# A graph layer on one Trainium2 core: the 128-wide second product as three f32r matmuls in place of one f32 matmul

## The chip, the core and the metric

The kernel runs on one core of one Trainium2 chip. The metric is the device time of one execution in microseconds. Before the change three runs took 735.31, 735.33 and 735.83 us.

## The reference

x is 8192 x 128, adj 8192 x 8192, W_agg 128 x 128 and w has 8192 entries, all float32.

```python
agg = relu(matmul(matmul(adj, x), W_agg))
s = sigmoid(w)[:, None]
layer = s * agg + (1.0 - s) * x
out = layernorm(x + layer)        # over the 128 features, eps 1e-5, no scale or shift
```

## The kernel before

**Tiling.** The rows of the output are cut into 16 blocks of 512. For block b the first product y^T = x^T adj_b^T (128 x 512, one PSUM bank) is summed over 64 chunks of 128 nodes. Four chunks make a group: one DMA of 1 MB from `adj_groups` into one of 8 slots of `adj_raw`. There are 256 groups, 16 for each block.

**Splitting.** The first product is made of f32r matmuls of 512 columns, with each operand split into a high part (rounded to f32r) and a low part (the rest): high x high, high x low, low x high. For a group, ScalarE writes `adj_high` (L235, one ACTIVATE over 2048 columns), VectorE subtracts it to get `adj_low` (L349), and TensorE does 4 x 3 matmuls (`multiply`, L493). `adj_high` and `adj_low` have 4 ring slots: ScalarE waits with group n until TensorE has used group n-4, and SP reloads a slot of `adj_raw` when VectorE has made the low part of the group 8 earlier. x is split in the same way into `x_high` (L257) and `x_low` (L363), 16 pieces of 512 columns, loaded by SP into `x_stage` (L200) with 4 slots.

**Order.** The first three blocks are woven: `ORDER` takes one group of each in turn, 48 in all, so that x can arrive along with them; x piece g is loaded and split just ahead of adj group 3g. After that the blocks follow one another, 16 groups each. All engines run the same order, each in its own program, joined by semaphores.

**The end of a block** is laid between the groups of a later block. `end_begins(b)` is the group at which it begins: four groups after the block's last one in the steady part, 12 groups apart for the first blocks (`SPACING`). `AT` says how many groups later each step comes, always ahead of that group's own split or matmuls on its engine:

```python
AT = Steps(copy=0, product=0, gate=4, mix=5, stats=6, root=8, invert=9, normalize=10, store=11)
```

Copy: ScalarE copies y from PSUM to `y_t` (L264). Product: TensorE makes `agg` = y W_agg, 4 tiles of 128 rows, each one f32 matmul with 128 columns (`second_product`, L472; the profile shows two records and two weight loads for each). Gate: ScalarE applies ReLU and the gate (L277). Mix: VectorE adds the weighted x (L374); `residual`, x put together again from its parts, comes from GpSimd (L541). Stats, root, invert: the row statistics, on VectorE and ScalarE. Normalize and store: ScalarE. For the last block nothing follows, and the same steps are done one after the other behind the last group (`LAST`), the copy of y in two halves so that TensorE can begin after the first, gate and mix tile by tile, the normalizing shared between ScalarE and VectorE.

Of the kernel before, what the change touches and what calls it, by code (L numbers as in the profile page):

```python
# [6 lines left out]
F32 = mybir.dt.float32  # L7
F32R = mybir.dt.float32r
ALU = mybir.AluOpType
ACT = mybir.ActivationFunctionType  # L10

P = 128
NODES = 8192
D = 128
# [3 lines left out]
BLOCKS = NODES // BLOCK  # L18
LAST = BLOCKS - 1
TILES = BLOCK // P  # L20
# [21 lines left out]
BANKS = 4  # L42


X_SLOTS = 4


Steps = namedtuple("Steps", "copy product gate mix stats root invert normalize store")
AT = Steps(copy=0, product=0, gate=4, mix=5, stats=6, root=8, invert=9, normalize=10, store=11)

SPACING = 12

# [15 lines left out]
def bank_of(b):  # L68
    return b % BANKS if b < STEADY - 1 else 2 + b % 2
# [20 lines left out]
def build(nc, adj_groups, x_rows, gate_w, w_agg, out_rows):  # L90
    with ExitStack() as ctx:  # L91
        def sbuf(name, shape, dtype=F32):
            return ctx.enter_context(nc.sbuf_tensor(name, shape, dtype))
# [4 lines left out]
        def semaphore(name):  # L98
            return ctx.enter_context(nc.semaphore(name))
# [9 lines left out]
        weights = sbuf("weights", [D, D])  # L109
        gate_logits = sbuf("gate_logits", [P, BLOCKS, TILES])  # L110
        gate = sbuf("gate", [P, BLOCKS, TILES])
        keep = sbuf("keep", [P, BLOCKS, TILES])

        y_t = sbuf("y_t", [D, TILES, P])


        rows = (sbuf("rows", [P, TILES, D]), x_stage[:, 0, :, :])
# [1 line left out]
        stats = sbuf("stats", [P, TILES, 6])  # L119
# [10 lines left out]
        product = sbuf("product", [P, TILES])  # L130
# [4 lines left out]
        y_acc = psum("y_acc", [D, BANKS, BLOCK])  # L135
# [17 lines left out]

        group_used = semaphore("group_used")

        y_copied = semaphore("y_copied")
        agg_ready = semaphore("agg_ready")
        gated_ready = semaphore("gated_ready")
        residual_ready = semaphore("residual_ready")
# [72 lines left out]
        def _(act):  # L232
# [24 lines left out]
                nc.scalar.activation(x_high[:, part, :], x_stage[:, n % X_SLOTS, :, :], ACT.Copy)\  # L257
                  .then_inc(x_high_ready, GROUP_CHUNKS)

            def copy_y(b, bank, first=0, end=TILES):  # L260


                act.wait_ge(group_used, groups_until(b))
                nc.scalar.activation(y_t[:, first:end, :].rearrange("d t p -> d (t p)"),  # L264
                                     y_acc[:, bank, first * P:end * P], ACT.Copy)\
                  .then_inc(y_copied, end - first)

            def gate_agg(b, parity, has_stored=True, tile_by_tile=False):
                if has_stored:
# [29 lines left out]
            def stream(s, ends, last=False):  # L299
                for g in range(GROUPS):  # L300
                    for b, parity, bank, begins in ends:
                        if g == begins + AT.copy:
                            copy_y(b, bank)
                        if g == begins + AT.gate:
                            gate_agg(b, parity, has_stored=not isinstance(b, int) or b >= 2)
                        if g == begins + AT.root:
                            root(b)
                        if g == begins + AT.normalize:
                            normalize(b, parity, TILES)
                        if g == begins + AT.store:  # L310
                            store(b, parity)
                    split_group(s, g, True, in_pieces=last and g >= GROUPS - RING,
                                early=last_piece_landed if last and g == GROUPS - 1 else None)
# [3 lines left out]
            for n, (b, g) in enumerate(ORDER[:WOVEN_GROUPS]):  # L317
                if b == 0:
                    split_x_high(g)
                split_group(n // GROUPS, n % GROUPS, n >= RING, in_pieces=n == 0,  # L320
                            early=first_piece_landed if n == 0 else None)
                if n == RING:
                    act.wait_ge(logits_landed, 16)
                    nc.scalar.activation(gate[:, :, :], gate_logits[:, :, :], ACT.Sigmoid)\
                      .then_inc(gate_ready, 1)
            act.wait_ge(eps_ready, 1)
            act.wait_ge(gate_ready, 1)

# [5 lines left out]
            stream(LAST - 1, ends_in(LAST - 1))  # L334
            stream(LAST, ends_in(LAST), last=True)

            copy_y(LAST, 3, 0, TILES // 2)
            copy_y(LAST, 3, TILES // 2, TILES)
            gate_agg(LAST, 1, tile_by_tile=True)
            root(LAST)  # L340
            normalize(LAST, 1, TILES // 2)
# [2 lines left out]
        def _(dve):  # L344
# [15 lines left out]
            def split_x_low(n):  # L360
                dve.wait_ge(x_high_ready, (n + 1) * GROUP_CHUNKS)
                part = slice(n * GROUP_CHUNKS, (n + 1) * GROUP_CHUNKS)
                nc.vector.tensor_tensor(x_low[:, part, :], x_stage[:, n % X_SLOTS, :, :],  # L363
                                        x_high[:, part, :].bitcast(F32), ALU.subtract)\
                  .then_inc(x_low_ready, GROUP_CHUNKS)

            def mix(b, parity, tile_by_tile=False):
                dve.wait_ge(residual_ready, b + 1)
# [58 lines left out]

            def stream(s, ends, last=False):
                for g in range(GROUPS):
                    for b, parity, _, begins in ends:  # L430
                        if g == begins + AT.mix:
                            mix(b, parity)
                        if g == begins + AT.stats:
                            moments(b, parity)
                        if g == begins + AT.invert:
                            invert(b)
                    split_group(s, g, in_pieces=last and g >= GROUPS - RING)

            nc.vector.memset(eps[:, :], EPS).then_inc(eps_ready, 1)
            for n, (b, g) in enumerate(ORDER[:WOVEN_GROUPS]):  # L440
                if b == 0:
# [3 lines left out]
            nc.vector.tensor_scalar(keep[:, :, :], gate[:, :, :], -1.0, 2.0,  # L445
                                    ALU.mult, ALU.add).then_inc(keep_ready, 1)
            dve.wait_ge(keep_ready, 1)
            for s in range(WOVEN, STEADY):
                stream(s, ends_in(s))
            with dve.Fori(STEADY // 2, BLOCKS // 2 - 1) as pair:  # L450
# [2 lines left out]
            stream(LAST - 1, ends_in(LAST - 1))  # L453
            stream(LAST, ends_in(LAST), last=True)

            mix(LAST, 1, tile_by_tile=True)
            moments(LAST, 1)
            invert(LAST)
# [8 lines left out]
        @block.tensor  # L467
        def _(pe):

            def second_product(first, end):  # L470
                for t in range(first, end):
                    nc.tensor.matmul(agg[:, t, 0:D], y_t[:, t, :], weights[:, :],  # L472
                                     start=True, stop=True).then_inc(agg_ready, 1)

            def end_block(b, has_before):
                pe.wait_ge(y_copied, TILES * (b + 1))
                if has_before:  # L480

                    pe.wait_ge(gated_ready, TILES * b)
                second_product(0, TILES)

            def multiply(s, g, chunk_group, bank):
                for c in range(GROUP_CHUNKS):
                    chunk = chunk_group * GROUP_CHUNKS + c
                    if c % EDGE == 0:
                        pe.wait_ge(low_ready, CHUNKS * s + GROUP_CHUNKS * g + c + EDGE)
                    part = slice(c * BLOCK, (c + 1) * BLOCK)  # L490
                    for n, (x_part, adj_part) in enumerate(
                            ((x_high, adj_high), (x_high, adj_low), (x_low, adj_high))):
                        last = nc.tensor.matmul(y_acc[:, bank, :], x_part[:, chunk, :],  # L493
                                                adj_part[:, g % RING, part],
                                                start=(chunk == 0 and n == 0),
                                                stop=(chunk == CHUNKS - 1 and n == 2))
                last.then_inc(group_used, 1)

            def stream(s, bank, ends):

                if isinstance(s, int):
                    before = [b for b in range(s) if bank_of(b) == bank]
                    if before:
                        pe.wait_ge(y_copied, TILES * (before[-1] + 1))
                else:
                    pe.wait_ge(y_copied, TILES * (s - 1))
                for g in range(GROUPS):
                    for b, _, _, begins in ends:
                        if g == begins + AT.product:
                            end_block(b, not isinstance(b, int) or b > 0)  # L510
                    multiply(s, g, g, bank)

            for n, (b, g) in enumerate(ORDER[:WOVEN_GROUPS]):
                if b == 0:
                    pe.wait_ge(x_low_ready, GROUP_CHUNKS * (g + 1))
                multiply(n // GROUPS, n % GROUPS, g, b)

            pe.wait_ge(weights_landed, 16)
            for s in range(WOVEN, STEADY):
                stream(s, bank_of(s), ends_in(s))  # L520
            with pe.Fori(STEADY // 2, BLOCKS // 2) as pair:
                stream(2 * pair, 2, [End(2 * pair - 1, 1, 3, RING)])
                stream(2 * pair + 1, 3, [End(2 * pair, 0, 2, RING)])

            pe.wait_ge(gated_ready, TILES * LAST)
            pe.wait_ge(y_copied, TILES * LAST + TILES // 2)
            second_product(0, TILES // 2)
            pe.wait_ge(y_copied, TILES * BLOCKS)
            second_product(TILES // 2, TILES)

        @block.gpsimd
        def _(pool):
# [37 lines left out]
```

## Time and profile before

| | |
|---|---|
| median of three runs | 735.33 us |
| the profiled execution: time, span | 735.47 us, 733.6 us |
| TensorE busy, records | 715.4 us (98%), 3200 |
| VectorE, ScalarE, GpSimd busy | 645.7 us (88%), 551.6 us (75%), 50.6 us (7%) |
| mean granted TensorE clock | 0.998 |
| read from HBM, written | 272.73 MB, 4.19 MB |

The span is from the first to the last instruction; the execution's time has 1.87 us more around it. Engines are PE (TensorE matmuls), PEld (its weight loads, which overlap matmuls), DVE (VectorE), ACT (ScalarE), POOL (GpSimd) and SP (SyncE, which issues loads). L472 is line 472 of the kernel. A matmul's record lasts from its start to its last result, so records of a dense stream overlap, and the time from one start to the next is the pace.

### The profile page before, as it was taken

Reading aid. Unit: us, or ns where it says so; the run is one execution under the profiler, and the core shown is the slowest. Engines: PE = TensorE matmul, PEld = TensorE weight load, DVE = VectorE, ACT = ScalarE, POOL = GpSimd, SP = SyncE. Lnnn points to the kernel's source line nnn. Section 1 sums busy time; section 2 is a strip of 40 time slices with the busy share of each in tenths; the row PEclk is TensorE's granted clock in tenths of the full one; section 3 lists DMA queues with packets and bytes.
Section 4 is the critical chain, followed back from the end, with each engine's and each line's share of the span. In section 5 each row is a group of like instructions: output and inputs, shape, how many; then the busy total and the mean of one; then the engine's idle time right before and its main releaser. Section 6 shows DMA issues by size and latency. Waiting matters only on the chain.

```text
span 733.6 us, 9503 instructions
## 1 busy us (share of the span) xinstructions
PE 715.4 (98%) x3200; PEld 591.9 (81%) x3200; DVE 645.7 (88%) x601; ACT 551.6 (75%) x440; POOL 50.6 (7%) x20
## 2 busy tenths in 40 slices
PE   5999999999999999999999999999999999999995
PEld 3778888788888888888888888888888888888884
DVE  4989999999999899999999989899898999889894
ACT  5877777878786877778777777777777776877772
POOL 0000000010101010110101010010101001010010
PEclk9999999999999999999999999999999999999999
DMA  8999999999999999999999999999999999999920
GB/s 356 417 419 418 419 417 420 422 420 421 420 422 406 396 365 402 367 411 362 404 359 396 377 399 372 421 350 401 377 374 419 347 407 373 382 402 358 414 98 15
DMA packets 42081, 277.37 MB, mean 378 GB/s; under 512 B 4800, under 2 KB 4928, under 8 KB 9536
## 3 DMA queue, kind: packets, MB, share of 16 engines
q1 hardware_dynamic: 39600, 272.91, 93.1%
q10 hardware_dynamic: 2448, 4.03, 1.5%
q8 instruction: 19, 0.31, 0.2%
q14 instruction: 14, 0.11, 0.1%
HBM read 272.73 MB, written 4.19 MB: 377 GB/s over the span
## 4 chain that ended last, share of the span: by engine, by line
PE 80%; DMA 14%; DVE 3%; ACT 2%; SPq 1%; issue 0%; ACTq 0%; DVEq 0%
PE y_acc L493 78%; DMA adj_raw<-adj_groups 14%; DVE adj_low L349 2%; PE agg L472 2%; ACT adj_high L235 2%; SPq L185 0%; SPq L200 0%; DVE x_stage L374 0%; DVE stats L383 0%; ACT x_stage L289 0%; SPq L191 0%; SPq L193 0%; ACT y_t L264 0%; ACTq L91 0%; ACT x_stage L277 0%
## 5 line engine op out<-in xcount | busy, mean ns | idle before, releaser
L349 DVE TENSOR_TENSOR adj_low<-adj_raw,adj_high 128x2048 fp32r<-128x2048 f32 (+1 forms) x261 | 579.9, 2252 | 67.7 <-ACT adj_high L235 66.8
L235 ACT ACTIVATE adj_high<-adj_raw 128x2048 fp32r<-128x2048 f32 (+1 forms) x261 | 488.3, 1883 | 140.8 <-PE y_acc L493 108.8
L493 PE MATMUL y_acc<-adj_high,x_high 128*128 128x512 f32 x1024 | 401.5, 392 | 9.8 <-DVE adj_low L349 9.8
L493 PE MATMUL y_acc<-adj_low,x_high 128*128 128x512 f32 x1024 | 399.4, 390 | 0.0
L493 PE MATMUL y_acc<-adj_high,x_low 128*128 128x512 f32 x1024 | 399.2, 390 | 0.0
L493 PEld LDWEIGHTS y_acc<-adj_high,x_high 128*128 128x128 f32 x1024 | 192.8, 188 | 52.2 <-issue 10.9
L493 PEld LDWEIGHTS y_acc<-adj_high,x_low 128*128 128x128 f32 x1024 | 192.8, 188 | 40.3
L493 PEld LDWEIGHTS y_acc<-adj_low,x_high 128*128 128x128 f32 x1024 | 192.8, 188 | 39.2
L541 POOL TENSOR_TENSOR residual<-x_high,x_low 128x512 f32<-128x512 f32 x16 | 50.4, 3152 | 652.2 <-DVE rows L374 275.3
L289 ACT ACTIVATE rows<-rows,shift,rstd 128x128 f32<-128x128 f32 x32 | 13.2, 484 | 12.7 <-DVE shift L424 12.7
L289 ACT ACTIVATE x_stage<-x_stage,shift,rstd 128x128 f32<-128x128 f32 x30 | 12.4, 484 | 12.5 <-DVE shift L424 12.5
L472 PEld LDWEIGHTS agg<-weights,y_t 128*128 128x128 f32 x128 | 16.6, 191 | 2.2 <-issue 1.0
L472 PE MATMUL agg<-weights,y_t 128*128 128x128 f32 x128 | 16.9, 275 | 0.6 <-ACT y_t L264 0.6
L363 DVE TENSOR_TENSOR x_low<-x_stage,x_high 128x512 fp32r<-128x512 f32 x16 | 11.0, 685 | 4.8 <-ACT x_high L257 4.8
L374 DVE SCALAR_TENSOR_TENSOR x_stage<-residual,keep,x_stage 128x128 f32<-128x128 f32 x32 | 9.1, 345 | 7.0 <-ACT x_stage L277 7.0
L264 ACT ACTIVATE y_t<-y_acc 128x512 f32<-128x512 f32 (+1 forms) x17 | 9.3, 551 | 7.3 <-PE y_acc L493 7.3
L257 ACT ACTIVATE x_high<-x_stage 128x512 fp32r<-128x512 f32 x16 | 9.8, 613 | 0.0
L277 ACT ACTIVATE x_stage<-agg,gate 128x128 f32<-128x128 f32 x32 | 9.0, 364 | 0.4 <-PE agg L472 0.4
L374 DVE SCALAR_TENSOR_TENSOR rows<-residual,keep,rows 128x128 f32<-128x128 f32 x32 | 9.1, 345 | 0.0
L277 ACT ACTIVATE rows<-agg,gate 128x128 f32<-128x128 f32 x32 | 9.0, 362 | 0.0
L383 DVE BATCH_NORM_STATS2 stats<-x_stage 128x6 f32<-128x128 f32 x32 | 6.9, 280 | 0.0
L383 DVE BATCH_NORM_STATS2 stats<-rows 128x6 f32<-128x128 f32 x32 | 6.9, 277 | 0.0
(24 smaller groups left out, 43.9 us busy)
## 6 DMA issues: line engine op xcount, KB each, us to landing
adj_raw<-adj_groups SPq DMA_DIRECT2D x254, 1024.0 KB, 7.8
x_stage<-x_rows SPq DMA_DIRECT2D x16, 256.0 KB, 17.1
adj_raw<-adj_groups SPq DMA_DIRECT2D x4, 512.0 KB, 5.7
out_rows<-rows ACTq DMA_DIRECT2D x8, 256.0 KB, 6.7
out_rows<-x_stage ACTq DMA_DIRECT2D x7, 256.0 KB, 7.0
out_rows<-x_stage SPq DMA_DIRECT2D x1, 256.0 KB, 2.0
weights<-w_agg ACTq DMA_DIRECT2D x1, 64.0 KB, 5.0
gate_logits<-gate_w ACTq DMA_DIRECT2D x1, 32.0 KB, 3.0
```

Source lines behind the costliest of these rows:

```text
L235: nc.scalar.activation(adj_high[:, ring_slot, part], adj_raw[:, slot, part], ACT.Copy).then_inc(high_ready, end - first)
L257: nc.scalar.activation(x_high[:, part, :], x_stage[:, n % X_SLOTS, :, :], ACT.Copy)\
L264: nc.scalar.activation(y_t[:, first:end, :].rearrange("d t p -> d (t p)"), y_acc[:, bank, first * P:end * P], ACT.Copy)\
L277: nc.scalar.activation(rows[parity][:, t, :], agg[:, t, 0:D], ACT.Relu, scale=gate[:, b, t:t + 1]).then_inc(gated_ready, 1)
L289: last = nc.scalar.activation(rows[parity][:, t, :], rows[parity][:, t, :], ACT.Identity, scale=rstd[:, t:t + 1], bias=shift[:, t:t + 1])
L349: nc.vector.tensor_tensor(adj_low[:, g % RING, part], adj_raw[:, g % SLOTS, part], adj_high[:, g % RING, part].bitcast(F32), ALU.subtract)\
L363: nc.vector.tensor_tensor(x_low[:, part, :], x_stage[:, n % X_SLOTS, :, :], x_high[:, part, :].bitcast(F32), ALU.subtract)\
L374: last = nc.vector.scalar_tensor_tensor(rows[parity][:, t, :], residual[:, t, :], keep[:, b, t:t + 1], rows[parity][:, t, :], ALU.mult, AL ...
L383: last = nc.vector.bn_stats(stats[:, t, :], rows[parity][:, t, :])
L472: nc.tensor.matmul(agg[:, t, 0:D], y_t[:, t, :], weights[:, :], start=True, stop=True).then_inc(agg_ready, 1)
L493: last = nc.tensor.matmul(y_acc[:, bank, :], x_part[:, chunk, :], adj_part[:, g % RING, part], start=(chunk == 0 and n == 0), stop=(chunk ...
L541: nc.gpsimd.tensor_tensor(residual[:, :, :], x_high[:, tiles, :].bitcast(F32), x_low[:, tiles, :].bitcast(F32), ALU.add)\
```

## The change

`y_t` and its plain f32 product go. ScalarE's copy of y becomes the making of `y_high` (f32r, all 512 columns at once, in the last block too); a step `low` is added one group later, in which VectorE makes `y_low` from PSUM and `y_high`; W_agg is split once into `weights_high` and `weights_low` after the woven groups; each tile of the second product is three f32r matmuls with 128 columns. Everything that waited for the copy of y now waits for `y_low`, one count for each block. `x_stage` has two slots in place of four, so the load of x piece g waits for `x_low` of piece g-2.

```diff
-X_SLOTS = 4
+X_SLOTS = 2
-AT = Steps(copy=0, product=0, gate=4, mix=5, stats=6, root=8, invert=9, normalize=10, store=11)
+AT = Steps(copy=0, low=1, product=0, gate=4, mix=5, stats=6, root=8, invert=9, normalize=10, store=11)
...
-            def copy_y(b, bank, first=0, end=TILES):
+            def split_y_high(b, bank):
                 act.wait_ge(group_used, groups_until(b))
-                nc.scalar.activation(y_t[:, first:end, :].rearrange("d t p -> d (t p)"),
-                                     y_acc[:, bank, first * P:end * P], ACT.Copy)\
-                  .then_inc(y_copied, end - first)
+                nc.scalar.activation(y_high.rearrange("d t p -> d (t p)"), y_acc[:, bank, :], ACT.Copy)\
+                  .then_inc(y_high_ready, 1)
...
+            act.wait_ge(weights_landed, 16)
+            nc.scalar.activation(weights_high[:, :], weights[:, :], ACT.Copy)\
+              .then_inc(weights_high_ready, 1)
...
-            copy_y(LAST, 3, 0, TILES // 2)
-            copy_y(LAST, 3, TILES // 2, TILES)
+            split_y_high(LAST, bank_of(LAST))
...
+            def split_y_low(b, bank):
+                dve.wait_ge(y_high_ready, b + 1)
+                if not isinstance(b, int) or b > 0:
+                    dve.wait_ge(agg_ready, TILES * b)
+                nc.vector.tensor_tensor(y_low.rearrange("d t p -> d (t p)"), y_acc[:, bank, :],
+                                        y_high.rearrange("d t p -> d (t p)").bitcast(F32),
+                                        ALU.subtract).then_inc(y_low_ready, 1)
...
-                    for b, parity, _, begins in ends:
+                    for b, parity, bank, begins in ends:
+                        if g == begins + AT.low:
+                            split_y_low(b, bank)
...
+            dve.wait_ge(weights_high_ready, 1)
+            nc.vector.tensor_tensor(weights_low[:, :], weights[:, :], weights_high[:, :].bitcast(F32),
+                                    ALU.subtract).then_inc(weights_low_ready, 1)
...
+            split_y_low(LAST, bank_of(LAST))
             mix(LAST, 1, tile_by_tile=True)
...
-            def second_product(first, end):
-                for t in range(first, end):
-                    nc.tensor.matmul(agg[:, t, 0:D], y_t[:, t, :], weights[:, :],
-                                     start=True, stop=True).then_inc(agg_ready, 1)
+            def second_product():
+                for t in range(TILES):
+                    for n, (y_part, weights_part) in enumerate(
+                            ((y_high, weights_high), (y_high, weights_low), (y_low, weights_high))):
+                        last = nc.tensor.matmul(agg[:, t, 0:D], y_part[:, t, :], weights_part[:, :],
+                                                start=n == 0, stop=n == 2)
+                    last.then_inc(agg_ready, 1)
 
             def end_block(b, has_before):
-                pe.wait_ge(y_copied, TILES * (b + 1))
+                pe.wait_ge(y_low_ready, b + 1)
...
-            pe.wait_ge(gated_ready, TILES * LAST)
-            pe.wait_ge(y_copied, TILES * LAST + TILES // 2)
-            second_product(0, TILES // 2)
-            pe.wait_ge(y_copied, TILES * BLOCKS)
-            second_product(TILES // 2, TILES)
+            end_block(LAST, True)
```

## Rows read from the trace of the kernel before

**Rows 1.** The page: busy time of the engines, and TensorE's granted clock.

```profile
PE 715.4 (98%) x3200; PEld 591.9 (81%) x3200; DVE 645.7 (88%) x601; ACT 551.6 (75%) x440; POOL 50.6 (7%) x20
...
PEclk9999999999999999999999999999999999999999
```

**Rows 2.** The chain that ended last: start us, us, what.

```profile
113.18 17.04 DMA adj_raw<-adj_groups
...
132.96 3.28 DVE adj_low L349
...
136.37 13.85 PE y_acc L493 x60
...
183.77 0.89 PE agg L472 x8
...
424.93 43.54 PE y_acc L493 x192
468.46 0.89 PE agg L472 x8
...
724.24 0.39 ACT y_t L264
...
724.77 0.47 PE agg L472 x2
...
725.33 0.38 ACT x_stage L277
...
725.81 1.15 DVE x_stage L374 x4
```

**Rows 3.** Waits, 151 to 724 us: total us, times, longest us.

```profile
ACT adj_high L235 <- PE y_acc L493: 107.0, 149, 0.9
DVE adj_low L349 <- ACT adj_high L235: 52.3, 67, 1.4
```

**Rows 4.** Groups by shape: count, busy us, mean ns, idle before.

```profile
L349 DVE TENSOR_TENSOR adj_low<-adj_raw,adj_high 128x2048 fp32r<-128x2048 f32 x251 | 568.2, 2293 | 66.3 <-ACT adj_high L235 65.5
...
L493 PE MATMUL y_acc<-adj_high,x_high 128*128 128x512 f32 x1024 | 401.5, 392 | 9.8 <-DVE adj_low L349 9.8
...
L472 PE MATMUL agg<-weights,y_t 128*128 128x128 f32 x128 | 16.9, 275 | 0.6 <-ACT y_t L264 0.6
...
L363 DVE TENSOR_TENSOR x_low<-x_stage,x_high 128x512 fp32r<-128x512 f32 x16 | 11.0, 685 | 4.8 <-ACT x_high L257 4.8
...
L257 ACT ACTIVATE x_high<-x_stage 128x512 fp32r<-128x512 f32 x16 | 9.8, 613 | 0.0
...
L264 ACT ACTIVATE y_t<-y_acc 128x512 f32<-128x512 f32 x15 | 8.6, 574 | 0.0
...
L445 DVE TENSOR_SCALAR keep<-gate 128x64 f32<-128x64 f32 x1 | 0.2, 181 | 0.0
```

**Rows 5.** DMA, 20 to 136 us: all, and the adj loads' issues.

```profile
DMA packets 8089, 48.57 MB, mean 419 GB/s; under 512 B 897, under 2 KB 897, under 8 KB 2587
...
adj_raw<-adj_groups SPq DMA_DIRECT2D x42, 1024.0 KB, 17.5
```

**Rows 6.** VectorE in order of time: start us, us, instructions merged.

```profile
140.83 6.86 DVE L349 TENSOR_TENSOR adj_low<-adj_raw,adj_high 128x2048 fp32r<-128x2048 f32 x3
...
174.62 11.10 DVE L349 TENSOR_TENSOR adj_low<-adj_raw,adj_high 128x2048 fp32r<-128x2048 f32 x5 [1.39 <-ACT adj_high L235]
...
462.42 2.29 DVE L349 TENSOR_TENSOR adj_low<-adj_raw,adj_high 128x2048 fp32r<-128x2048 f32 x1 [0.42 <-ACT adj_high L235]
```

**Rows 7.** TensorE's matmuls in order of time, 10 to 13 us.

```profile
10.10 0.63 PE L493 MATMUL y_acc<-adj_high,x_high 128*128 128x512 f32 x1
...
12.66 0.63 PE L493 MATMUL y_acc<-adj_high,x_high 128*128 128x512 f32 x1
```

**Rows 8.** TensorE's weight loads in order of time, from 136 us.

```profile
136.34 0.19 PEld L493 LDWEIGHTS y_acc<-adj_high,x_high 128*128 128x128 f32 x1 [0.94 <-issue]
136.45 0.19 PEld L493 LDWEIGHTS y_acc<-adj_low,x_high 128*128 128x128 f32 x1
136.68 0.19 PEld L493 LDWEIGHTS y_acc<-adj_high,x_low 128*128 128x128 f32 x1
```

More of the change, by code:

```diff
@@ L42 @@
 BANKS = 4
-X_SLOTS = 4
-Steps = namedtuple("Steps", "copy product gate mix stats root invert normalize store")
-AT = Steps(copy=0, product=0, gate=4, mix=5, stats=6, root=8, invert=9, normalize=10, store=11)
+X_SLOTS = 2
+Steps = namedtuple("Steps", "copy low product gate mix stats root invert normalize store")
+AT = Steps(copy=0, low=1, product=0, gate=4, mix=5, stats=6, root=8, invert=9, normalize=10, store=11)
 SPACING = 12
@@ L112, in build @@
         keep = sbuf("keep", [P, BLOCKS, TILES])
-        y_t = sbuf("y_t", [D, TILES, P])
+        weights_high = sbuf("weights_high", [D, D], F32R)
+        weights_low = sbuf("weights_low", [D, D], F32R)
+        y_high = sbuf("y_high", [D, TILES, P], F32R)
+        y_low = sbuf("y_low", [D, TILES, P], F32R)
         rows = (sbuf("rows", [P, TILES, D]), x_stage[:, 0, :, :])
@@ L154, in build @@
         group_used = semaphore("group_used")
-        y_copied = semaphore("y_copied")
+        weights_high_ready = semaphore("weights_high_ready")
+        weights_low_ready = semaphore("weights_low_ready")
+        y_high_ready = semaphore("y_high_ready")
+        y_low_ready = semaphore("y_low_ready")
         agg_ready = semaphore("agg_ready")
@@ L302, in stream @@
                         if g == begins + AT.copy:
-                            copy_y(b, bank)
+                            split_y_high(b, bank)
                         if g == begins + AT.gate:
@@ L468, in _ @@
         def _(pe):
-            def second_product(first, end):
-                for t in range(first, end):
-                    nc.tensor.matmul(agg[:, t, 0:D], y_t[:, t, :], weights[:, :],
-                                     start=True, stop=True).then_inc(agg_ready, 1)
+            def second_product():
[5 more added lines that the diff above has]
+                    last.then_inc(agg_ready, 1)
             def end_block(b, has_before):
-                pe.wait_ge(y_copied, TILES * (b + 1))
+                pe.wait_ge(y_low_ready, b + 1)
                 if has_before:
                     pe.wait_ge(gated_ready, TILES * b)
-                second_product(0, TILES)
+                second_product()
             def multiply(s, g, chunk_group, bank):
@@ L503, in stream @@
                     if before:
-                        pe.wait_ge(y_copied, TILES * (before[-1] + 1))
+                        pe.wait_ge(y_low_ready, before[-1] + 1)
                 else:
-                    pe.wait_ge(y_copied, TILES * (s - 1))
+                    pe.wait_ge(y_low_ready, s - 1)
                 for g in range(GROUPS):
@@ L516, in _ @@
                 multiply(n // GROUPS, n % GROUPS, g, b)
-            pe.wait_ge(weights_landed, 16)
+            pe.wait_ge(weights_low_ready, 1)
             for s in range(WOVEN, STEADY):
```

## The prediction

> **What bounds the kernel now.** I read the page first: TensorE is busy for 98% of the span, VectorE 88%, ScalarE 75%, and the granted clock reads full in all slices [rows 1]. Shares don't say which stage is bound by what, so next the chain of work that ended last [rows 2]. Up to 130 us it runs through adj transfers with one ScalarE and one VectorE piece between them: the kernel waits for HBM. From 136.37 us on it is TensorE alone: stretches of the first product (192 matmuls in 43.54 us), then 0.89 us with 8 records of the second, 15 times up to 724 us. The reader is to see that every nanosecond of L472 between 136 and 724 us lies on the path; nothing hides it. The waits agree [rows 3]: in 151 to 724 us ScalarE waits 149 times for TensorE and VectorE 67 times for ScalarE, while TensorE appears in no row as the one that waits. After 724 us there is a tail of some 9 us, a chain through all engines.
>
> The other views are for prices. The groups by shape give durations [rows 4]. From the chain: 43.54 us / 192 = 0.2268 us from one f32r matmul (512 columns) to the next, and 0.89 / 8 = 0.111 us per f32 record (128 columns, two records for each matmul: 128 records for 64 tiles) [rows 2, 4].
>
> **The change, part by part.** *Staging of x.* Load g of x now waits for x_low of g-2 in place of g-4. VectorE makes that behind adj group 3g-7, while the adj load just before has waited for group 3g-9: SP, and each adj load queued behind it, is held for two groups more. In this stage a load lands 17.5 us after its issue, at 419 GB/s [rows 5]; 1 MB (1.049 MB) takes 2.5 us. So 17.5 - 2 x 2.5 - 0.7 (L363) = 11.8 us, over four loads, remain queued at the DMA engines. I take 0. Without that cover each of the 14 waiting x loads would cost at most its own 0.7 us: 9.6 us.
>
> *Weights.* One ACTIVATE and one TENSOR_TENSOR of 128 columns, between 0.18 us (L445, 64 columns) and 0.69 us (L363, 512 columns) each. VectorE does its part at 140.8 us, right after L445, ahead of group 48 [rows 6]. That group's low part ends at about 140.83 + 2.29 = 143.1 us, and TensorE wants it at 136.37 + 3 x 2.72 = 144.5 us. Cover 1.4 us against at most 0.7: I take 0; uncovered it is 0.7 once.
>
> *High part of y.* ScalarE still copies 512 columns from PSUM, 574 ns, in the same place: 0, 15 times [rows 4].
>
> *Low part of y.* VectorE gets one subtraction of 128x512 per block: L363 has that shape, 685 ns; adj_low's 2293 ns / 4 = 573 ns bounds it from below, and as for PSUM as a source, ScalarE's copy from PSUM (574) is no slower than its one from SBUF (613) [rows 4]. I take 0.69 us. Queued behind it is the low part of the next adj group, which TensorE wants; its wait for y_high is already met, since ScalarE copies y before its own split of `begins`, which VectorE waits for anyway. The tightest place is blocks 1 to 8, whose ends lie 12 groups apart: VectorE does five low parts in a row from 174.62 us, 11.10 us, groups 60 to 64 [rows 6]. The third ends at 174.62 + 3 x 2.22 = 181.3; y_low would be there at 182.1, and TensorE begins the second product at 183.77 [rows 2, 6]: 1.7 us to spare. In the later blocks the low part before y_low ends at 462.42 + 2.29 = 464.7, y_low at 465.5, and the product begins at 468.46: 3 us. I take 0 in all 15.
>
> *The second product.* Eight f32 records go, twelve f32r matmuls of 128x128 by 128 columns come (3 for each of 4 tiles). No row has an f32r matmul this narrow, so its price p is bounded from both sides. Below: columns alone, a quarter of the wide one, 0.2268 / 4 = 0.057 us. Above: the wide one itself, 0.2268 us. Between them, 0.111: the f32 record of the same shape, and also the time from the first f32r weight load after a pause (136.34) to the second (136.45), which starts with the first matmul [rows 4, 8]. Which is nearest? The f32r row has something that columns don't explain: 512 columns at 2.4 GHz are 213.3 ns, the row says 226.8. Were that a fixed addition, it would stand at the lower clock too; but in 10.10 to 12.66 us six matmuls take 2.56 us, 0.427 each, just 512 / 1.2 GHz [rows 7] (the granted-clock column reads full there too; the spacing is that of 1.2 GHz). That is the form of a maximum: columns, or a time of 0.227 us per f32r instruction that columns don't set. It is also the form of a slightly short supply of moving data, which would make narrow ones cheap; one width can't tell. And there is a second road to the same price: a narrow f32r matmul made as the f32 one is, with two records of 0.111 us, is 0.222 us. I take the row that is nearest in type, p = 0.225 between these two, over the one nearest in shape. Then a block's second product is 12 x 0.225 = 2.70 us in place of 0.89, +1.81; 15 blocks, +27.2 us. The low end, 0.057, gives -0.21 a block and -3.1 us; 0.111 gives 1.33, +0.44 and +6.6 us.
>
> Beside this stands a rule of the Trainium skill, "TensorE: Matmul & The Clock Gate", section "Back-to-back issue gap": a warm matmul follows the one before after N/2.4 + 2.5 ns, 55.8 ns at 128 columns. At 512 columns it says 215.8, and this trace has 226.8 for f32r, so it doesn't hold here to 5%. By it the product would take 12 x 0.056 = 0.67 us, and with a tail of +0.9 the run 732.9 us; by the row of the type it is 765.0.
>
> *The tail.* Before: ScalarE copies the first half of y (0.39 from 724.24), TensorE starts at 724.77, the first tile is there 0.47 later, ScalarE 725.33, VectorE 725.81 to 726.96 for four tiles [rows 2]. Now a full copy, 0.57 (+0.18); then 0.06 of handing over and 0.69 of VectorE: +0.93 until TensorE starts. With p the last tile is there 0.08 (load) + 11p + 0.28 (a matmul's own way) later: 2.83 us for 0.225, after which come 0.09 + 0.38 + 0.10 + 0.35 for ScalarE and VectorE, 3.75 from TensorE's start to the end of L374 where it was 726.96 - 724.77 = 2.19. Tail: +0.93 + 1.56 = +2.5 us. With p = 0.111 it is 1.58 + 0.92 = 2.50, so +0.93 + 0.31 = +1.2; with 0.057 VectorE sets the pace as now, +0.9.
>
> *Sum.* 27.2 + 2.5 = 29.7 us on the profiled execution's 735.47, of which 733.6 is span: 765.2. That execution lies 0.14 above the median of 735.33 of the runs: 765.0.
>
> **The rivals.**
> *B, a narrow f32r matmul costs what the f32 record costs*, p = 0.111. For it: same shape, and a first weight load of 0.11 us, so the load need not hold it longer [rows 8]. Against it: only the form of 0.2268. 6.63 + 1.24 = 7.9: 743.2.
> *C, columns alone*, p = 0.057, the weight load hidden behind the matmul before. This one ends on the other side: -3.1 + 0.9 = -2.2, 733.1. It decides below p = 0.069, where 15 x (0.89 - 12p) covers the tail's 0.93. For it: wide f32r matmuls hide their loads whole. Against it: 0.057 is shorter than the 0.11 that a load takes. It is the case that the rule above would make.
> *D, load and columns one after the other*, p = 0.111 + 0.057 = 0.168: 15 x (2.02 - 0.89) = 16.9, with 1.9 for the tail 754.1. Against it: after 136.45 the loads follow each other at the matmuls' own 0.23 us, though matmul and load one after the other would take 0.34 [rows 8].
> *E, a wait takes over*, on top of B: VectorE is more than 1.7 us late in the tight place, and TensorE stands before the second product for y_low; or the x loads let the DMA queue run dry. A low part can take 1 us more, as the one at 132.96 did, 3.28 for 2.29 [rows 2]; were VectorE late by 2.4 us so, 0.7 us would be lost in each of 8 blocks, 5.6 us: 748.8. By x alone it would be up to 743.2 + 9.6 = 752.8. Against both: the covers above.
>
> **How the numbers follow.** This kernel's three runs lie within 0.07%, and I call 0.2%, 1.5 us, what can be told. Chances: forecast 0.48, B 0.34, C 0.08, D 0.05, E 0.05. The likeliest time is 765.0, its own range 762 to 768 (a p of 0.209 at the low end; at the high end p = 0.2268 makes 0.3 us and the rest is a cover that fails). For 8 in 10 the range must reach B with its margin, down to 741; C is left out, with a few in a hundred above 768. Faster: C with p near its end, 0.06. Same: p between 0.061 and 0.077, 0.03. Slower: all else, 0.91.
>
> **What would show it.** In the profile after: twelve to twenty-four records of agg per block, with the chain giving 2.7 us to them between first-product pieces (1.3 in B, 0.7 in C); 24 records a block would be the second road, 12 the first. The first product's 0.2268 unchanged; no row in which TensorE waits for y_low before 724 us; a y_low of 0.6 to 0.75 us; the chain leaving the adj transfers near 136 us as now; a tail of about 12 us after the last first-product matmul. Wrong above all if p is not near 0.22; then B, C or D can be read from the same row. Wrong in a second way if the chain stays on transfers past 140 us, or shows VectorE between 136 and 724 us.

## The result and the profile after

The changed kernel takes 743.56 us (median of 4 runs, 743.22 to 743.67) where the kernel before takes 735.40 (also 4 runs, 735.31 to 735.83): a ratio of 1.0111, 95% interval 1.0099 to 1.0124. It is slower, as forecast, but by 8.2 us and not by 29.7. That is close to rival B's figure, 743.2.

The page of the changed kernel, busy time and granted clock, against [rows 1]:

```profile
PE 722.9 (97%) x3264; PEld 599.1 (81%) x3264; DVE 654.1 (88%) x618; ACT 551.7 (74%) x440; POOL 50.7 (7%) x20
...
PEclk9999999999999999999999999999999999999998
```

The chain that ended last (start us, us, what), against [rows 2]:

```profile
132.88 3.26 DVE adj_low L356
...
136.27 13.86 PE y_acc L515 x60
...
184.18 1.29 PE agg L496 x12
...
429.19 43.63 PE y_acc L515 x192
472.82 1.29 PE agg L496 x12
...
731.49 0.61 ACT y_high L270
...
732.12 0.70 DVE y_low L379
...
732.87 0.56 PE agg L496 x3
...
733.52 0.38 ACT x_stage L282
...
734.00 1.23 DVE x_stage L390 x4
```

The shape of the chain is the same. TensorE takes over at 136.27 (136.37 before). A block's second product is 12 records, 1.29 us for 0.89, and the stretch between is 43.63 for 43.54: +0.49 a block, +7.4 us over 15. With the start 0.1 us earlier, the last first-product matmul is over at 731.47, 7.3 us later than before (724.16). From there to the end of L374, now L390, it is 3.76 us for 2.80, +1.0. 7.3 + 1.0 is the whole difference of the spans, 741.9 - 733.6 = 8.3.

Groups by shape (count, busy us, mean ns, idle before), new operations only:

```profile
L496 PE MATMUL agg<-weights_high,y_low 128*128 128x128 f32 x64 | 17.7, 276 | 0.0
...
L379 DVE TENSOR_TENSOR y_low<-y_acc,y_high 128x512 fp32r<-128x512 f32 x16 | 11.0, 685 | 6.0 <-ACT y_high L270 6.0
...
L467 DVE TENSOR_TENSOR weights_low<-weights,weights_high 128x128 fp32r<-128x128 f32 x1 | 0.3, 293 | 0.0
L332 ACT ACTIVATE weights_high<-weights 128x128 fp32r<-128x128 f32 x1 | 0.3, 290 | 0.0
```

64 records for each of the three kinds: each f32r matmul is one record, where an f32 one was two. The record lasts 276 ns, as the f32 one's 275 [rows 4]. y_low takes the 685 ns of L363, from PSUM too.

The chain counts a piece from the end of the record before it. The starts show the pace p itself. TensorE in order of time (start us, us), one block's product and the first-product matmuls behind it:

```profile
184.01 0.22 PE L496 MATMUL agg<-weights_high,y_high 128*128 128x128 f32 x1
184.07 0.28 PE L496 MATMUL agg<-weights_low,y_high 128*128 128x128 f32 x1
184.19 0.27 PE L496 MATMUL agg<-weights_high,y_low 128*128 128x128 f32 x1
...
185.19 0.28 PE L496 MATMUL agg<-weights_high,y_low 128*128 128x128 f32 x1
185.30 0.45 PE L515 MATMUL y_acc<-adj_high,x_high 128*128 128x512 f32 x1
185.59 0.40 PE L515 MATMUL y_acc<-adj_low,x_high 128*128 128x512 f32 x1
```

And before the change:

```profile
183.61 1.05 PE L472 MATMUL agg<-weights,y_t 128*128 128x128 f32 x8
184.42 0.48 PE L493 MATMUL y_acc<-adj_high,x_high 128*128 128x512 f32 x1
```

From 184.07 to 185.30 eleven starts take 1.23 us: p is 0.112. From the product's first start to the next wide one it is 1.29 us for 0.81, +0.48, so nearly all of the +0.49 is in the product.

VectorE in the tight place (start us, us, merged), against [rows 6]:

```profile
175.03 6.70 DVE L356 TENSOR_TENSOR adj_low<-adj_raw,adj_high 128x2048 fp32r<-128x2048 f32 x3 [1.39 <-ACT adj_high L241]
181.64 0.68 DVE L379 TENSOR_TENSOR y_low<-y_acc,y_high 128x512 fp32r<-128x512 f32 x1
182.24 4.49 DVE L356 TENSOR_TENSOR adj_low<-adj_raw,adj_high 128x2048 fp32r<-128x2048 f32 x2
```

y_low is there at 182.32. TensorE's first weight load for the product starts at 183.79 and its first matmul at 184.01: the cover held, with 1.5 us. In the waits between 151 and 724 us TensorE again stands in no row as the one that waits; its one wait for y_low is in the tail.

### The profile page after: what moved, and what is told of

The parts are those of the page before. It is cut to its first block, busy times and chain, and to the rows that moved or that the text cites. A ratio compares the mean times of both kernels' runs of the same rounds, so it can differ in the third digit from the quotient of the medians.

```text
span 741.9 us, 9641 instructions
## 1 busy us (share of the span) xinstructions
PE 722.9 (97%) x3264; PEld 599.1 (81%) x3264; DVE 654.1 (88%) x618; ACT 551.7 (74%) x440; POOL 50.7 (7%) x20
## 4 chain that ended last, share of the span: by engine, by line
PE 80%; DMA 13%; DVE 3%; ACT 2%; issue 2%; SPq 0%; ACTq 0%; DVEq 0%
PE y_acc L515 78%; DMA adj_raw<-adj_groups 12%; PE agg L496 3%; DVE adj_low L356 2%; ACT adj_high L241 2%; DVE x_low L370 0%; DMA x_stage<-x_rows 0%; SPq L206 0%; ACT L263 0%; DVE x_stage L390 0%; DVE stats L399 0%; DVE y_low L379 0%; ACT x_high L263 0%; ACT y_high L270 0%; ACT x_stage L294 0%
## 5 line engine op out<-in xcount | busy, mean ns | idle before, releaser
L496 PE MATMUL agg<-weights_high,y_high 128*128 128x128 f32 x64 | 16.8, 262 | 1.4 <-DVE y_low L379 1.4
L496 PE MATMUL agg<-weights_high,y_low 128*128 128x128 f32 x64 | 17.7, 276 | 0.0
L496 PE MATMUL agg<-weights_low,y_high 128*128 128x128 f32 x64 | 17.6, 275 | 0.0
L379 DVE TENSOR_TENSOR y_low<-y_acc,y_high 128x512 fp32r<-128x512 f32 x16 | 11.0, 685 | 6.0 <-ACT y_high L270 6.0
L270 ACT ACTIVATE y_high<-y_acc 128x512 fp32r<-128x512 f32 x16 | 9.2, 575 | 7.2 <-PE y_acc L515 7.2
L496 PEld LDWEIGHTS agg<-weights_high,y_high 128*128 128x128 f32 x64 | 12.2, 191 | 2.4 <-DVE y_low L379 1.8
L496 PEld LDWEIGHTS agg<-weights_low,y_high 128*128 128x128 f32 x64 | 12.2, 191 | 0.6
L496 PEld LDWEIGHTS agg<-weights_high,y_low 128*128 128x128 f32 x64 | 12.3, 192 | 0.0
L390 DVE SCALAR_TENSOR_TENSOR x_stage<-residual,keep,x_stage 128x128 f32<-128x128 f32 x32 | 9.2, 346 | 1.2 <-ACT x_stage L282 1.2
## 6 DMA issues: line engine op xcount, KB each, us to landing
x_stage<-x_rows SPq DMA_DIRECT2D x16, 256.0 KB, 11.9
```

What stands on the lines that cost most here:

```text
L270: nc.scalar.activation(y_high.rearrange("d t p -> d (t p)"), y_acc[:, bank, :], ACT.Copy)\
L379: nc.vector.tensor_tensor(y_low.rearrange("d t p -> d (t p)"), y_acc[:, bank, :], y_high.rearrange("d t p -> d (t p)").bitcast(F32), ALU.s ...
L390: last = nc.vector.scalar_tensor_tensor(rows[parity][:, t, :], residual[:, t, :], keep[:, b, t:t + 1], rows[parity][:, t, :], ALU.mult, AL ...
L496: last = nc.tensor.matmul(agg[:, t, 0:D], y_part[:, t, :], weights_part[:, :], start=n == 0, stop=n == 2)
```

## The experiments

The span is accounted for; what is open is why p is 0.11. Theory **load**: a narrow f32r matmul takes as long as the load of its 128 weight columns. Rivals: its columns move at half the rate (**half rate**), or any f32r matmul has this floor (**floor**).

**Fewer moving columns.** Edit, in the product:

```diff
-                        last = nc.tensor.matmul(agg[:, t, 0:D], y_part[:, t, :], weights_part[:, :],
+                        cols = D if n == 0 else D // 2
+                        last = nc.tensor.matmul(agg[:, t, 0:cols], y_part[:, t, :],
+                                                weights_part[:, 0:cols],
```

> The changed kernel, but in each tile the two correcting matmuls (high x low, low x high) have 64 moving columns in place of 128: the corrections of the right half of agg are left out. The weight loads stay at 128 columns. Theory 'load': the 0.111 us of a narrow f32r matmul is the time of its weight load, so nothing changes: 743.5 us, 0.111 us pace. Rival 'half rate': narrow f32r matmuls take their columns at half the rate, 128 in 0.111; then 8 of 12 cost 0.056, -0.44 us for each of 15 blocks, 736.6 us. Rival 'floor': a fixed least time of 0.11 us for any f32r matmul: 743.5 us, as 'load'.

743.58 us, ratio 1.0115 (1.0098 to 1.0132): nothing gained by halving the columns of 8 in 12. Half rate falls.

**Fewer loaded columns.** Edit:

```diff
-                            ((y_high, weights_high), (y_high, weights_low), (y_low, weights_high))):
-                        last = nc.tensor.matmul(agg[:, t, 0:D], y_part[:, t, :], weights_part[:, :],
-                                                start=n == 0, stop=n == 2)
+                            ((y_high, weights_low), (y_low, weights_high), (y_high, weights_high))):
+                        held = P if n == 2 else P // 2
+                        last = nc.tensor.matmul(agg[0:held, t, 0:D], y_part[:, t, 0:held],
+                                                weights_part[:, :], start=True, stop=True)
```

> The changed kernel, but in each tile the two correcting matmuls hold 64 columns of y in place of 128 (a weight load of half the size) and still move 128 columns; the full matmul comes last and overwrites, so the corrections are left out altogether. Theory 'load': the 8 of 12 cost the larger of 0.056 (load) and 0.057 (columns), -0.43 us for each of 15 blocks and -0.3 in the tail: about 736.7 us. Rivals 'half rate' and 'floor': the load doesn't matter, 743.5 us. With the run of 64 moving columns this tells the three apart.

737.07 us, ratio 1.0027 (1.0017 to 1.0037). The chains of these two kernels, the one with 64 moving columns first, show it in the product itself:

```profile
607.47 1.26 PE agg L497 x12
```

```profile
602.23 0.93 PE agg L497 x12
```

With half the load 12 matmuls take 0.93 us: 4 x 0.112 + 8 x 0.060. Half the columns leave 1.26. The load theory stands, floor falls. Holding 64 columns also halves the rows of agg that a matmul writes; the bf16 bursts further down write all 128 rows at 0.056 us each, so the writing alone doesn't set 0.112.

**One wide matmul for two narrow ones.** Edit: `weights_high` and `weights_low` become halves of one tile, and

```diff
...
+                    nc.tensor.matmul(agg[:, t, 0:2 * D], y_high[:, t, :], weights_pair[:, :],
+                                     start=True, stop=False)
+                    last = nc.tensor.matmul(agg[:, t, 0:D], y_low[:, t, :], weights_high[:, :],
+                                            start=False, stop=True)
```

> The changed kernel, but high and low weights lie side by side and y_high takes both in one matmul of 256 moving columns; y_low x high weights follows, so there are 8 matmuls for 12. Adding the second half (y_high x low weights) to the first is left out. Theory 'load': 256 columns cost about what the load costs, 256 x 0.443 ns = 0.113 us, so 8 x 0.112 = 0.90 us a block for 1.38: 743.5 - 15 x 0.48 = 736.3 us and a bit less in the tail. Rival 'half rate': 256 columns take 0.222, 4 x 0.333 = 1.33: 743.5 us. Rival 'fixed addition' (columns at 2.4 GHz and 13.5 ns): 0.120 for the wide one, 736.8 us.

736.46 us, ratio 1.0020 (1.0011 to 1.0030), beside the 736.3 of the load theory: under the load, 128 more columns are nearly free. TensorE in order of time:

```profile
149.79 0.34 PE L495 MATMUL agg<-weights_pair,y_high 128*128 128x256 f32 x1
...
150.03 0.34 PE L495 MATMUL agg<-weights_pair,y_high 128*128 128x256 f32 x1
```

A wide matmul and the narrow one behind it take 0.24 us by these rows, close to the two f32 records' 0.222. The addition of the second half is left out here; with it still to pay, this points to nothing better than the kernel before.

**The frame alone: f32 product, everything else as changed.** Edit:

```diff
+                    last = nc.tensor.matmul(agg[:, t, 0:D], y_high[:, t, :].bitcast(F32),
+                                            weights[:, :], start=True, stop=True)
```

> The changed kernel, all its splits, waits and tail kept, but the second product is one plain f32 matmul for each tile, of y_high and the whole weights: the low part of y is made and waited for, but left out of the product. Theory: all of the loss inside the stream is the four more TensorE instructions per block (12 at 0.111 for 8 at 0.111), so this kernel stands at before + the longer tail, 735.4 + 0.9 = 736.3 us. Rival: a part of the loss is VectorE's work or the waits; then it stays near 743 us or in between.

736.06 us, ratio 1.0011 (1.0002 to 1.0021): +0.9 us over the kernel before, 735.18 in the same set of runs. All splits and waits together cost what the tail costs; the other 7.3 us are the product.

**VectorE's share twice.** Edit, ahead of the subtraction that is there:

```diff
+                nc.vector.tensor_tensor(x_stage[:, 1, :, :].rearrange("d t p -> d (t p)"),
+                                        y_acc[:, bank, :],
+                                        y_high.rearrange("d t p -> d (t p)").bitcast(F32),
+                                        ALU.subtract)
```

> The changed kernel with VectorE's subtraction for y_low done twice in every block, the first time into the second slot of x_stage, which is free by then. Nothing is left out. Theory: VectorE's 0.7 us per block is covered inside the stream and on the path only in the tail: +0.7 us once, 744.2 us. Rival: VectorE's time counts in every block, +10 us, 754 us; or the cover of 1.7 us in the first blocks is used up by the second 0.7: up to some tenths of a us in 8 blocks, 745 to 747 us.

744.30 us, 0.7 over the changed kernel (1.0 when each is set against the kernel before in its own set of runs, 735.18 and 735.40): the tail's one, and not the 10 us of all blocks. In the tight place the twin ended at 182.26 and y_low at 182.86, still ahead of the product's first weight load at 183.73. So VectorE's 11 us in 16 blocks are covered outside the tail, with room.

**Two slots for x alone.** Edit, in the kernel before:

```diff
-X_SLOTS = 4
+X_SLOTS = 2
```

> The kernel before with x staged in two slots in place of four, nothing else. Theory: the load queue never runs dry, 735.4 us. Rival: the later x loads hold the adj loads up; each of 14 could cost 0.1 to 0.7 us, 737 to 745 us.

735.29 us against 735.18, ratio 1.0000 (0.9991 to 1.0009). No cost. The x loads do go out later (in the changed kernel, 20 to 136 us, they land 11.9 us after their issue, where it was 17.1), and the adj loads still move at a mean of 419 GB/s there.

**Widths.** Edit in the changed kernel, ahead of group 48:

```diff
+            for load, cols in ((128, 32), (128, 64), (128, 128), (128, 192), (128, 256),
+                               (128, 384), (128, 512), (64, 128), (32, 128), (64, 64), (32, 512)):
+                for n in range(12):
+                    nc.tensor.matmul(agg[0:load, n % TILES, 0:cols],
+                                     x_high[:, n, 0:load],
+                                     x_high[:, 16:20, :].rearrange("p c d -> p (c d)")[:, 0:cols],
+                                     start=True, stop=True)
```

> The changed kernel with bursts of 12 f32r matmuls each, once, after the woven groups and ahead of group 48: loads of 128 columns with 32, 64, 128, 192, 256, 384 and 512 moving columns; then loads of 64 with 128, 32 with 128, 64 with 64, and 32 with 512. They write agg before it is used, so nothing is left out. The pace within each burst is what is looked at. Theory 'load': 0.111 us flat for 32 to 192, 0.113 to 0.12 for 256, 0.17 for 384, 0.227 for 512; loads of 64 and 32 with 128 columns 0.057; 64 with 64 about 0.055; 32 with 512 0.227. 'Half rate': 0.028, 0.056, 0.111, 0.167 and more, then the wide ones cheap again. 'Floor': 0.111 up to 256 whatever the load. For the form of the 0.2268: 384 columns at 0.170 says a rate of 0.443 ns a column, 0.1735 says 13.5 ns on top. Whole time: 12 x about 1.35 = +16 us, 760 us.

763.71 us, one run. The first two bursts (32 and 64 moving columns, loads of 128) go at 0.112 us each. Then the clock falls, in the middle of the third. Stretches of this run (us, busy times, then PEclk, DMA share, GB/s):

```profile
144.80:147.00 2.20, 2.20 (x22) 2.17 (x20) 2.20 (x2) 1.63 (x2) 0.00 (x0) 1.00 1.00 417
148.00:153.00 5.00, 5.00 (x25) 5.00 (x25) 2.67 (x2) 0.00 (x0) 0.00 (x0) 0.50 1.01 415
153.00:156.00 3.00, 3.00 (x18) 3.00 (x17) 0.00 (x0) 0.00 (x0) 0.00 (x0) 0.74 1.02 423
```

0.50 is the level of 1.2 GHz. At it, matmuls with 128, 192 and 256 moving columns all start 0.213 us apart, where 256 columns alone would take 0.213 and 128 only 0.107. So a load of 128 f32r columns takes 256 cycles at 1.2 GHz, two for a column; at 2.4 GHz these would be 0.107 us, and 0.112 is measured. TensorE had done 24 matmuls of 32 and 64 columns without a pause, and four of 128, before the clock fell, and those of 128 to 256 before it rose again. The figures of the upper level were taken anew, with 12 wide matmuls ahead of each burst (the same loop, with types too):

> The kernel with the bf16 low part, and once, ahead of group 48, thirteen bursts of 10 matmuls, each behind 12 wide f32r ones that keep the clock at its higher level. Bursts: f32r with loads of 128 columns and 32, 64, 128, 192, 256, 384 moving ones; f32r with loads of 64 and 256, 128 moving ones; f32 with loads of 128 and 64 (128 moving); bf16 with 512, 256, 128 moving. Nothing is left out. Theory 'load, two cycles a column': f32r 0.112 us for 32 to 192 columns, 0.120 for 256 (columns and 13.5 ns), 0.1735 for 384, 0.120 for load 64 with 256, 0.067 or less for load 64 with 128; f32 records of 128 columns 0.112, and with the load of 64 still 0.107 or more, since their columns take two passes; bf16 0.216, 0.109, 0.056. Rival: a floor for f32r of about 0.112 whatever the load: excluded if the load of 64 is faster. Time: about 735 - 11 + 13 x 12 x 0.227 + 10 x 1.7 = 776 us.

800.62 us, one run, where 776 was expected: the frame is the bf16 kernel below, which takes 747 us and not the 724 that the sum used. TensorE in order of time, bursts of ten merged, each row with its last matmul's own way of 0.22 to 0.38 us in it; L532 are the wide ones between:

```profile
155.74 1.23 PE L541 MATMUL agg<-x_high 128*128 128x128 f32 x10
156.80 2.98 PE L532 MATMUL agg<-x_high 128*128 128x512 f32 x12
159.62 1.26 PE L541 MATMUL agg<-x_high 128*128 128x192 f32 x10
...
163.53 1.36 PE L541 MATMUL agg<-x_high 128*128 128x256 f32 x10
...
167.47 1.92 PE L541 MATMUL agg<-x_high 128*128 128x384 f32 x10
...
171.98 1.30 PE L541 MATMUL agg<-x_high 128*64 128x256 f32 x10
...
175.87 0.76 PE L541 MATMUL agg<-x_high 128*64 128x128 f32 x10
...
179.26 2.39 PE L541 MATMUL agg<-x_high 128*128 128x128 f32 x20
...
184.32 2.40 PE L541 MATMUL agg<-x_high 128*64 128x128 f32 x20
...
189.54 2.33 PE L541 MATMUL agg<-x_half 128*128 128x512 bf16 x10
...
194.45 1.27 PE L541 MATMUL agg<-x_half 128*128 128x256 bf16 x10
...
198.32 0.73 PE L541 MATMUL agg<-x_half 128*128 128x128 bf16 x10
```

From start to start, settled, in us (x20 are the f32 records; 32 and 64 moving columns, and loads of 32, are from the run before):

| loaded columns, type | 32 | 64 | 128 | 192 | 256 | 384 | 512 moving |
|---|---|---|---|---|---|---|---|
| 128, f32r | 0.112 | 0.112 | 0.112 | 0.112 | 0.120 | 0.1735 to 0.18 | 0.227 |
| 64, f32r | | 0.058 | 0.060 | | 0.114 | | |
| 32, f32r | | | 0.060 | | | | 0.225 to 0.234, not settled |
| 128, f32 record | | | 0.112 | | | | |
| 64, f32 record | | | 0.109 | | | | |
| 128, bf16 | | | 0.056 | | 0.109 | | 0.216 |

With 128 loaded columns f32r is the larger of the load (0.112) and columns at 2.4 GHz plus 13.5 ns: 106.7 + 13.5 = 120.2, 160 + 13.5 = 173.5, 213.3 + 13.5 = 226.8. The 13.5 ns are no constant of the type: with 64 loaded columns 256 moving ones took 0.114 us, 7 ns over their own 106.7, and with 32 loaded ones 128 moving took 0.060, again 7 over. What they are, no run tells. The f32 record has both limits at nearly the same height: half the load leaves it at 0.109, what 256 bf16 columns take, though it moves 128. That it moves them twice would fit this; no run shows it.

**Can the 13.5 ns be had back?** In the kernel before, `adj_low` becomes bf16 and a bf16 copy of x is held for it:

```diff
-                            ((x_high, adj_high), (x_high, adj_low), (x_low, adj_high))):
+                            ((x_high, adj_high), (x_half, adj_low), (x_low, adj_high))):
```

> The kernel before with one of the three matmuls of the first product in bf16: VectorE writes adj_low as bf16, and ScalarE makes a bf16 copy of x (16 more ACTIVATEs of 512 columns in the woven stage) which is held while adj_low moves. The product of the low part with x is rounded more coarsely than before. In the widths run an f32r matmul of 384 columns took 0.1735 us, which is its columns at 2.4 GHz and 13.5 ns, as at 512 (0.2268). Theory: the 13.5 ns belong to f32r operands and not to each matmul; a bf16 matmul takes 213.3 ns and about 2.5 (the Trainium skill, 'TensorE: Matmul & The Clock Gate', section 'Back-to-back issue gap', gives this sum). Then 1024 matmuls save 11 ns each, 11.3 us: 724 us, if the copies in the woven stage are covered. Rival: every matmul of 512 columns in this stream takes 0.2268, from the traffic around it: 735 us. Rival: the loads run into the adj transfers as TensorE gets faster, 256 MB at 419 GB/s being 641 us: no bound here.

747.11 us, ratio 1.0161 (1.0144 to 1.0178): slower, where the theory said 724 and its rival 735. Three matmuls took 0.693 us (the chain has 44.38 us for 192) where their own paces add up to 0.670. The weight loads in order of time:

```profile
460.22 0.10 PEld L499 LDWEIGHTS y_acc<-adj_low,x_half 128*128 128x128 bf16 x1 [0.28 <-issue]
460.23 0.20 PEld L499 LDWEIGHTS y_acc<-adj_high,x_low 128*128 128x128 f32 x1
```

The bf16 weight load was not started early: the loads stood still for 0.28 us ahead of it, it began at 460.22 and its own matmul at 460.23, where an f32r load begins with the matmul ahead of its own [rows 8]. Next, the four bf16 matmuls of a group in a row, behind its eight f32r ones:

```diff
...
+                for c, x_part, adj_part in [(c, x_part, adj_high) for c in range(GROUP_CHUNKS)
+                                            for x_part in (x_high, x_low)] + \
+                        [(c, x_half, adj_low) for c in range(GROUP_CHUNKS)]:
```

> The kernel with the bf16 low part, but within each group the eight f32r matmuls come first and the four bf16 ones last, so that a bf16 weight load follows an f32r matmul once in 12 in place of four times. Alternating, three matmuls took 0.697 us where 2 x 0.2268 + 0.216 is 0.670, and the bf16 load began only when the matmul before it was over. Theory 'switch': the loss of 0.028 us belongs to a change of type and comes once per group now: 8 x 0.2268 + 4 x 0.216 + 0.028 = 2.706 us for 2.722, -0.016 in 256 groups, -4 us: 731 us. Rival: it belongs to every bf16 matmul in a stream that reads f32r for the next: then the order changes nothing, 747 us.

736.26 us, ratio 1.0013 (1.0004 to 1.0022): +0.9 us over the kernel before, where the order in turn had +12.1. Grouping gives 11.2 us back, so taking the types in turn is most of the loss, but the forecast gain of 4 us did not come. TensorE in order of time:

```profile
530.72 0.40 PE L499 MATMUL y_acc<-adj_high,x_high 128*128 128x512 f32 x1
530.96 0.40 PE L499 MATMUL y_acc<-adj_high,x_low 128*128 128x512 f32 x1
...
532.12 1.04 PE L499 MATMUL y_acc<-adj_low,x_half 128*128 128x512 bf16 x4
```

The bf16 ones in a row start 0.216 us apart once settled; these rows give (1.04 - 0.38) / 3 = 0.22. But the f32r ones behind them go at 0.224 to 0.236, mean 0.232, and not at 0.2268. The same unsettled 0.23 follows the second product of the changed kernel for some ten matmuls (starts at 474.24, 474.47, 474.70, 474.94, ... 476.55), where the kernel before has only two; this is some 0.04 us of a block's +0.49. What makes it, and why a long uniform stream settles, no run tells. No version tried beats the kernel before.

## Why the prediction was wrong

- **The chain and what bounds it**: right. TensorE from 136.3 us to the tail, with the second product on the path in every block.
- **Staging of x, weights, y_high, y_low, all at nothing inside the stream**: right. Two slots alone: ratio 1.0000; the splits of the weights 0.29 us each and, with all other splits, within the 0.9 us of the run with the f32 product; y_low 685 ns for 0.69; twice y_low only +0.7 in all. The cover of 1.7 us was read with two slips: 181.3 + 0.69 is 182.0, not 182.1, and the chain's 183.77 is where the record before ends, while the product's first matmul started at 183.61. That leaves 1.6 to the first matmul; 1.7 was measured there (182.32 to 184.01), 1.5 to the first weight load.
- **The price p of a narrow f32r matmul, 0.225**: the step that failed. It is 0.112, the lower of the two near rows, where the sum needed 0.225: 12 of them made +0.49 us a block and not +1.81. "I take the row that is nearest in type over the one nearest in shape" was argued from the form of 0.2268: no fixed addition, since at 1.2 GHz there is none, so a maximum. The widths show a third form: 13.5 ns on top of the columns at 2.4 GHz (256, 384 and 512 columns all fit it under a load of 128), and none at 1.2 GHz. A difference between two clock levels was read as if only one thing changed between them. What was a maximum was another pair, load against columns, and for it the prediction had the row: the first f32r load after a pause, 0.11 us [rows 8]. It was used for rival B and outweighed. The second road, two records for each matmul, fell with the 64 records of a kind.
- **The sum**: with p = 0.111 the same working gave 743.2; 743.56 was measured. Inside the stream it is +0.49 a block where that working has +0.44, mostly for the unsettled matmuls behind the product. In the tail it is +1.0 for +1.2: the chain leaves TensorE after the first tile (agg x3) and goes on with VectorE's four, where the working had the last tile on the path.
- **The rivals**: B is what happened. C, columns alone, would need a hidden load; a load hides behind 256 columns, not behind 128. D, load and columns in turn, 0.168: they overlap. E: no wait took over.
- **The rule of the Trainium skill** weighed in the prediction ("TensorE: Matmul & The Clock Gate", section "Back-to-back issue gap", N/2.4 + 2.5 ns): for bf16 this case agrees, 0.216, 0.109 and 0.056 us at 512, 256 and 128 columns. For f32r it doesn't, 0.2268, 0.120 and 0.112. The section gives the formula as the gap without a budget for weight loads, and here the narrow f32r ones are held by just these. The same page's section "LDWEIGHTS (loading the stationary operand)" gives columns / 1.2 ns, 107 ns for 128. The f32r load comes near it at the upper clock, 0.112; at 1.2 GHz it took 0.213, and there the measurement decides.

## What to carry to other kernels

In these runs an f32r matmul's pace is the larger of its weight load and its moving columns, so ask of a narrow one what it loads: three f32r matmuls in place of one f32 one are three loads for two, and lose where the columns are too few to hide them. Price an unknown operation by the bound that binds at its shape, not by its type's row at another shape; and a law inferred from two clock levels needs a second width before it can carry a price. Work on an engine with a wait in its own stream (here VectorE's 11 us) can be free to the last block, where it is on the path once.

## What was not expected of the hardware

- A load of 128 f32r weight columns takes about two array cycles a column, 0.112 us at 2.4 GHz and 0.213 at 1.2; at 2.4 GHz matmuls of 32 to 192 columns all cost that.
- f32r matmuls of 256 to 512 columns under a load of 128 carry 13.5 ns beyond their columns at 2.4 GHz, bf16 ones 2.5; at 1.2 GHz 512 f32r columns take 0.427, nothing beyond.
- Behind an f32r matmul a bf16 weight load isn't started early; four bf16 matmuls, each between f32r ones, in every 12 cost 12 us over the run.
- TensorE fully occupied by matmuls of 32 and 64 columns was granted 0.50 of its clock soon behind two bursts of them, while the changed kernel's 12 matmuls of 128 columns, between wide ones, left it at 1.00.
